# Conditioned attention on one core: reads of the probabilities right behind their put, output projections 24 to 27 held for the last unit, first z normalised ahead of the vectors

## What was changed

SyncE issues the four reads of the probabilities (`move_probs(s)`) directly behind their put, in the same unit, ahead of the store and the puts of z2 and z. The output projections 24 (HELD) to 27 leave the loop and are laid between the steps of unit 31; the loop ends at unit 30, and what followed is written out for each engine. Unit 31's probabilities go to tiles of their own (`last_probs`, in z) and its y to `bank_t`; modulations 25 and 26 are on VectorE instead of ScalarE, and sequence 27 is turned on TensorE. At the start VectorE normalises the first four z ahead of the copies of the vectors, whose transpose now goes to `score[1]`. Calls in the loop are otherwise the same; what is left out below is banks, indices and conditions renamed or dropped to match.

```diff
         last_probsT = [v[0][:, h, :] for h in range(HPT)]
...
         z_banks = [bank_t, bank_y, score[2], score[3]]
-        h_banks = [score[0], score[1], score[2], score[3]]
-        o_banks = [bank_a, bank_t, bank_y, bank_b]
+
+        HELD = SEQS - 2 * GB
+        o_banks = dict(zip(range(HELD, SEQS), (bank_a, bank_b, bank_y, bank_a, bank_b, bank_y, bank_t, bank_a)))
 
         def part(n):
 
             return n % 2 if n < SEQS - GB else (n - 2) % 4
+
+        def hpart(n):
+
+            return n % 2 if n < HELD else n % 4
 
         ident_done, consts_done = sem("ident_done"), sem("consts_done")
...
         def within(m):
             return 0 <= m < SEQS
 
+        def y_bank(s):
+            return bank_t if s == LAST else bank_y
+
 
...
-            for s in range(SEQS + 3):
-                if within(s - 1) and s - 1 < LAST:
-                    move_probs(s - 1)
-                if 0 <= s - 5 < SEQS - GB:
+            for s in range(LAST - 1):
...
                     load_mask_parts(s // KT + 1)
-                if GB <= s - 3 < SEQS:
+                if GB <= s - 3:
                     load_res(s - 3)
-                if s < LAST:
-                    put_probs(s)
+                put_probs(s)
+                move_probs(s)
                 if s - 6 >= 0:
                     store(s - 6)
-                if 0 <= s - 4 < SEQS - GB:
+                if 0 <= s - 4:
                     put_z2(s - 4)
                 if ZD <= s + 7 < SEQS:
                     put_z(s + 7)
-            for n in range(SEQS - GB + 1, SEQS):
+
+            move_z2(LAST - 6)
+            load_res(LAST - 4)
+            put_z2(LAST - 5)
+            move_z2(LAST - 5)
+            put_probs(LAST - 1)
+            move_probs(LAST - 1)
+            for n in range(HELD, SEQS - GB):
+                store(n)
+                load_res(n + GB)
+            for n in range(SEQS - GB, SEQS):
                 store(n)
             for b in range(GB):
                 sp.wait_ge(stored[b], 16 * G)
...
+            for s in range(LAST):
+                scores(s)
                 if s == 0:
                     pe.wait_ge(v_added, 1)
                     project_v(2, bank_a)
...
                     pe.wait_ge(v_added, min(s + 4, SEQS))
                     project("k", s + 1)
-                if s == LAST:
-                    pe.wait_ge(out_added, s - 6)
-                    project_out(s - 6, bank_a)
-                    pe.wait_ge(pair_kept, LAST)
-                    turn_last_probs(0, bank_t)
-                    pe.wait_ge(k_kept, SEQS)
-                    turn_last_probs(1, bank_b)
-                    turn_last_probs(2, score[0])
                 if within(s - 1):
                     if s >= 2:
...
                     pe.wait_ge(zT_done, s + 5)
                     project_v(s + 4, bank_b)
 
+
+            scores(LAST)
+            pe.wait_ge(pair_kept, LAST - 1)
+            turn_probs(LAST - 1, 3)
+            turn_z2(HELD + 3, bank_b)
+            project_out(HELD, o_banks[HELD])
+            turn_last_probs(0)
+            pe.wait_ge(u_done, HELD + 4)
+            project_out(HELD + 1, o_banks[HELD + 1], 0, 6)
+            pe.wait_ge(y_done, LAST - 1)
+            weigh(LAST - 1)
+            turn_last_probs(1)
+            turn_last_probs(2)
+            turn_last_probs(3)
+            turn_y(LAST - 1)
+            project_out(HELD + 1, o_banks[HELD + 1], 6, 3)
+            weigh(LAST)
+            project_out(HELD + 1, o_banks[HELD + 1], 9, 3)
+            pe.wait_ge(y_done, LAST)
+            project_out(HELD + 2, o_banks[HELD + 2], 0, 4)
+            turn_y(LAST)
+            project_out(HELD + 2, o_banks[HELD + 2], 4, 8)
+            pe.wait_ge(out_added, HELD + 1)
+            project_out(HELD + 3, o_banks[HELD + 3], 0, 6)
+            turn_z2(SEQS - GB, score[0])
+            project_out(HELD + 3, o_banks[HELD + 3], 6, 6)
+            for i in range(1, GB):
+                turn_z2(SEQS - GB + i, score[i])
             for n in range(SEQS - GB, SEQS):
-                turn_z2(n, h_banks[n % GB])
-            project_out(SEQS - 5, bank_b)
-            for n in range(SEQS - GB, SEQS):
-                if o_banks[n % GB] is bank_a:
-                    pe.wait_ge(out_added, SEQS - 5)
-                if o_banks[n % GB] is bank_b:
-                    pe.wait_ge(out_added, SEQS - 4)
-                project_out(n, o_banks[n % GB])
+                if o_banks[n] is bank_t:
+                    pe.wait_ge(y_done, SEQS)
+                else:
+
+                    pe.wait_ge(out_added, n - 3 + 1 if n < LAST else n - 4 + 1)
+                project_out(n, o_banks[n])
 
 
         @block.scalar
...
                 sc.wait_ge(max_done, HPT * s + h + 1)
-                if s == LAST and h == 0:
-                    sc.wait_ge(p_put, 16 * LAST)
-                into = score[h] if s < LAST and h < MOVED else probs[h]
+                into = last_probs[h] if s == LAST else score[h] if h < MOVED else probs[h]
                 for b in range(GB):
                     c = h * GB + b
...
+                keep_k(s + 1)
                 if within(s - 1):
                     keep_y(s - 1)
                 if s == 2:
                 if within(s - 5):
                     if s == 5:
                         sc.wait_ge(mod_step, 5)
-                    modulate_moved(s - 5)
+                    if s - 5 <= HELD:
+                        modulate_moved(s - 5)
                     tanh(s - 5)
-            keep_h(SEQS - 5)
+            keep_h(HELD + 1)
+
+            sc.wait_ge(h_split, HELD + 1)
+            tanh(HELD + 2)
+            keep_probs(LAST - 1)
+            for h in range(HPT):
+                exponentials(LAST, h)
+            sc.wait_ge(h_split, HELD + 2)
+            tanh(HELD + 3)
+            keep_y(LAST - 1)
+            keep_h(HELD + 2)
+            keep_y(LAST)
+            keep_h(HELD + 3)
             tanh(SEQS - 4)
+            keep_h(SEQS - 4)
             tanh(SEQS - 3)
-            keep_h(SEQS - 4)
-            sc.wait_ge(h_split, SEQS - 5)
+            keep_h(SEQS - 3)
+            sc.wait_ge(h_split, HELD + 3)
             tanh(SEQS - 2)
-            keep_h(SEQS - 3)
-            sc.wait_ge(h_split, SEQS - 4)
+            keep_h(SEQS - 2)
+            sc.wait_ge(h_split, HELD + 4)
             tanh(SEQS - 1)
-            keep_h(SEQS - 2)
             keep_h(SEQS - 1)
 
 
...
-            split_h(SEQS - 5)
+            split_h(HELD + 1)
+            bias_res(HELD + 2)
+            bias_res(HELD + 3)
+            split_h(HELD + 2)
+            split_h(HELD + 3)
+            power(SEQS - GB, GB, var2, var2_done, rstd2, rstd2_done)
+            bias_res(SEQS - 4)
             split_h(SEQS - 4)
-            bias_res(SEQS - 4)
             bias_res(SEQS - 3)
             split_h(SEQS - 3)
+            split_h(SEQS - 2)
             bias_res(SEQS - 2)
-            split_h(SEQS - 2)
             split_h(SEQS - 1)
             bias_res(SEQS - 1)
...
                 V.transpose(z2_blocks.rearrange("p c k n -> p k c n"), y[(n // GB) % 2][:, n % GB, :].rearrange("p (k c n) -> p k c n", k=KT, c=HPT)).then_inc(z2_blocked, 1)
 
             def modulate(n, bank):
-                ve.wait_ge(z2_turned, n - (SEQS - GB) + 1)
+                ve.wait_ge(z2_turned, n - (HELD + 3) + 1)
                 for k in range(KT):
                     last = V.tensor_scalar(u_half[part(n)][:, k * P:(k + 1) * P], bank[:, k * P:(k + 1) * P], mod_tab[:, k, n:n + 1],
                                            mod_tab[:, KT + k, n:n + 1], ALU.mult, ALU.add)
+                last.then_inc(u_done, 1)
+
+            def modulate_moved(n):
+
+                ve.wait_ge(u_done, n)
+                ve.wait_ge(z2_moved, 64 * (n + 1))
+                for k in range(KT):
+                    last = V.tensor_scalar(u_half[part(n)][:, k * P:(k + 1) * P].rearrange("p (a n) -> p a n", a=GB), z2_turns[n % 2][:, :, k, :],
+                                           mod_tab[:, k, n:n + 1], mod_tab[:, KT + k, n:n + 1], ALU.mult, ALU.add)
                 last.then_inc(u_done, 1)
 
             def silu(n):
...
 
             stats_z(0, GB)
+            for m in range(GB):
+                normalise_z(m)
             ve.wait_ge(vec_turned, 1)
-            V.tensor_copy(vec_cols[:, :], bank_t[:, 0:64]).then_inc(vec_kept, 1)
+            V.tensor_copy(vec_cols[:, :], score[1][:, 0:64]).then_inc(vec_kept, 1)
             ve.wait_ge(vec_kept, 1)
             V.tensor_copy(norm_b_rep[:, :, :], vec_cols[:, C_NB:C_NB + KT].unsqueeze(2).broadcast_to([P, KT, HD])).then_inc(nbrep_done, 1)
-            for m in range(GB):
-                normalise_z(m)
             V.tensor_copy(mask_tab[:, :], vec_cols[:, C_MASK:C_MASK + SEQS]).then_inc(consts_done, 1)
 
...
+                maxima(s, 3)
                 if s + 5 < ZD:
                     split_z(s + 5, bank_y)
                 elif within(s + 5):
                     split_moved_z(s + 5)
-                if s < LAST:
```

(127 more changed lines are left out.)

## The computation

```python
# x: 32 x 128 x 512, cond: 32 x 1024, 16 heads of 32, all float32
xn = layer_norm(x, norm_w, norm_b)
q = (xn @ q_w + q_b).reshape(B, T, 16, 32)      # k, v the same way
att = einsum('bnhl,bmhl->bnmh', q, k) + (1 - mask) * -1e6
att = softmax(att, axis=2)
y = einsum('bnmh,bmhl->bnhl', att, v * mask).reshape(B, T, 512)
scale, shift = split(silu(cond) @ emb_w + emb_b)
h = layer_norm(y, sb_norm_w, sb_norm_b) * (1 + scale) + shift
out = x + silu(h) @ out_w + out_b
```

## Baseline

| | |
|---|---|
| time, median of 3 runs | 559.12 us |
| profiled execution | 560.12 us, span 558.3 us |
| TensorE (PE) busy | 510.3 us, 91% |
| VectorE (DVE), ScalarE (ACT), GpSimd (POOL) busy | 400.4, 364.1, 155.3 us |
| 300 to 400 us: PE, DVE, ACT busy | 97.33, 78.21, 76.60 us, granted clock 1.00 |
| 500 to 515, 515 to 530, 530 to 545, 545 to 558 us: PE busy | 11.66, 8.47, 11.67, 9.81 us |
| the same four: granted clock | 0.77, 0.84, 0.70, 1.00 |

### One profiled run, no edit

How to read it: one execution, slowest core, us unless ns; L and a number is a source line. 1 busy time by engine, 2 the same in 40 slices (tenths; PEclk the granted TensorE clock), 3 DMA queues, 4 the chain that set the end, 5 groups by cost and what they waited for, 6 DMA issues and landing times.

```text
span 558.3 us, 11808 instructions
## 1 busy us (share of the span) xinstructions
PE 510.3 (91%) x4143; PEld 391.8 (70%) x4143; DVE 400.4 (72%) x888; ACT 364.1 (65%) x1382; POOL 155.3 (28%) x149
## 2 busy tenths in 40 slices
PE   1998999989999999999999999999999999897577
PEld 1676776767777677777777777767776777666455
DVE  5755768688877777777778878777777666665393
ACT  1715576557776777778776777677777777676430
POOL 3121111032323222333324332222242222211145
PEclk9899999999999999999999999999999999997869
DMA  8743476446676777677776777577767566565213
GB/s 244 261 152 108 151 256 206 132 127 197 211 236 205 235 227 233 207 229 245 246 242 172 233 238 235 198 234 232 208 206 211 190 188 189 154 207 150 76 39 113
DMA packets 75922, 109.19 MB, mean 196 GB/s; under 512 B 8456, under 2 KB 48968, under 8 KB 75864
## 3 DMA queue, kind: packets, MB, share of 16 engines
q1 hardware_dynamic: 75592, 108.34, 62.2%
q0 software_dynamic: 160, 0.07, 0.1%
q10 hardware_dynamic: 112, 0.03, 0.0%
HBM read 63.01 MB, written 45.40 MB: 194 GB/s over the span
## 4 chain that ended last, share of the span: by engine, by line
PE 62%; ACT 18%; DVE 12%; POOL 3%; issue 3%; DMA 1%; ACTq 0%; DVEq 0%; POOLq 0%
PE bank_a L332 22%; PE bank_b L332 22%; ACT score L627 9%; PE score L391 4%; PE bank_y L434 4%; ACT probs L627 3%; PE bank_y L441 3%; PE bank_t L409 2%; DVE stats L900 2%; DVE y L892 2%; POOL rstd L744 1%; DVE y L913 1%; ACT q_T L598 1%; DVE late L930 1%; DMA yT<-in_mask_BxS_ff_dram 1%
## 5 line engine op out<-in xcount | busy, mean ns | idle before, releaser
L627 ACT ACTIVATE score<-score,neg_max 128x128 f32<-128x128 f32 x372 | 130.0, 369 | 0.4
L749 POOL TENSOR_TENSOR v<-v,mask_tab 128x512 f32<-128x512 f32 x32 | 33.4, 1045 | 230.9 <-DVE v L867 230.9
L656 ACT ACTIVATE hT_hi<-late 128x512 fp32r<-128x512 f32 x30 | 19.0, 632 | 108.0 <-DVE late L930 108.0
L627 ACT ACTIVATION_READ_ACCUMULATOR score<-score,neg_max 128x1 f32 x372 | 87.9, 236 | 0.0
L873 DVE TENSOR_REDUCE neg_max<-score 128x4 f32<-128x512 f32 x128 | 79.2, 677 | 3.9 <-PE score L400 3.9
L880 DVE STREAM_TRANSPOSE p_blocks<-score 128x512 f32<-128x512 f32 x93 | 65.8, 710 | 20.9 <-ACT score L627 20.6
L890 DVE RECIPROCAL rsum<-exp_sum 128x16 f32<-128x16 f32 x32 | 8.1, 252 | 78.0 <-PE bank_y L441 78.0
L744 POOL TENSOR_TENSOR rstd<-var,minus_half 128x1 f32<-128x1 f32 (+1 forms) x37 | 25.0, 680 | 114.4 <-DVE var L908 64.9
L332 PE MATMUL bank_a<-wo_hi,hT_hi 128*128 128x512 f32 x108 | 49.5, 459 | 7.4 <-POOL hT_lo L780 7.4
L332 PE MATMUL bank_a<-zT_hi,wq_hi 128*128 128x512 f32 x128 | 54.1, 423 | 0.2 <-DVE res L935 0.2
L776 POOL TENSOR_TENSOR res<-res,o_bias 128x512 f32<-128x512 f32 x32 | 52.1, 1630 | 0.4 <-DMA res<-in_x_dram 0.4
(11 more groups left out here) (182 smaller groups left out, 1213.5 us busy)
## 6 DMA issues: line engine op xcount, KB each, us to landing
p_dram<-p_blocks SPq DMA_DIRECT2D x31, 768.0 KB, 4.1
p_turns<-p_dram SPq DMA_DIRECT2D x124, 192.0 KB, 3.4
late<-z_dram SPq DMA_DIRECT2D x152, 64.0 KB, 3.1
z<-in_x_dram SPq DMA_DIRECT2D x32, 256.0 KB, 2.8
res<-in_x_dram SPq DMA_DIRECT2D x32, 256.0 KB, 3.0
out_dram<-res SPq DMA_DIRECT2D x32, 256.0 KB, 2.0
z_dram<-late SPq DMA_DIRECT2D x28, 256.0 KB, 2.0
z_dram<-z_blocks SPq DMA_DIRECT2D x20, 256.0 KB, 2.0
```

What stands on the lines that cost most here:

```text
L627: last = act_fn(into[:, cols], score[h][:, cols], ACT.Exp, bias=neg_max[:, s % 2, c:c + 1], accum_out=exp_sum[:, s % 2, c:c + 1])
L656: act_fn(hT_hi[part(n)][:, :, :], act[part(n)].rearrange("p (k n) -> p k n", k=KT), ACT.Copy).then_inc(hhi_done, 1)
L749: nc.gpsimd.tensor_tensor(mine, mine, mask_tab[:, m:m + 1].broadcast_to([P, D]), ALU.mult).then_inc(v_masked, 1)
```

## On the chip

The edit cost 4.8% of the run time.

The changed kernel takes 586.35 us (median of 4 runs, 583.54 to 587.37) against 559.08 us for the kernel before in the same runs: ratio 1.0485, 95% interval 1.0443 to 1.0527. It is 27 us slower; 547 us was predicted. The profiled execution's span is 581.7 us, at a granted clock of 0.976.

What follows compares the result with a forecast made beforehand. TensorE was taken to set the pace in the steady part, with the tail as main gain. 559.1 less 9 (tail), 3 (earlier reads) and 0.5 (head) gave 546.6 us; predicted 547 us, range 541 to 554.

Steps and rivals of the forecast that it cites:

- reading the probabilities sooner: Steady units: reads could go near 372.5 us instead of 374.71, some 2.2 us sooner; counted as 3 us saved.
- the wait of the weighting: TensorE, 300 to 400 us: waits for the turned probabilities, 6.6 us in 6 waits, longest 2.1; should vanish.
- strongest risk: DMA queue held until the put lands, about 1 us later each unit; with crowded VectorE 566 us; slower 0.04.
- ScalarE's and VectorE's loop: Steady units: maxima, exponentials and turning of y nearly as long as TensorE's work, taking back some of the gain.
- Its bound of about 1%: Steady part, 300 to 400 us: TensorE busy 97.33 of 100, so at most about 1% can come out.
- The tail: After the last unit's probabilities: y turned back at about 520 us instead of 529.00; net 9 us saved, the main term.
- The head: Start of the kernel: first z transposes, at 11.87 us, about 1 us sooner; 0.5 us counted.
- the crowding of VectorE: VectorE takes over three modulations and gets crowded; in the 566 us case this eats the tail's gain.

Runs made afterwards that it cites:

- both landings filled: Changed kernel with z's reads moved behind the put of the probabilities and the loads of x, mask and residual ahead of z2's reads: 550.41 us, ratio 0.9827.

## Looking back

### Why the prediction was wrong

The forecast was 547 us; 586.35 us was measured, 27 us slower than before. The main cause is the place of the probabilities' reads in the order in which SyncE issues all transfers: directly behind their put, they make SyncE wait until the put has landed, and everything behind them starts later. With the reads alone put back to the start of the next unit the changed kernel takes 550.05 us, 36.3 us less, and with that move alone the kernel before takes 590.73 us instead of 559.63.

**The step that failed: reading the probabilities sooner was counted as 3 us saved, and the queue's wait was left out of the sum.** The prediction set the time at which the reads could go against the wait of the weighting that they would end. It named the other side, a queue held until the put lands, as its strongest risk, but took it at about 1 us, perhaps 0.5 us a unit, and gave slower 4 in 100; 1.9 us a unit was measured, over 18 units. (Its 566 us for that case does not come out of its terms either: 546.6 + 30 x 0.5 + the tail's 9 is 570.6.) The whole ring should have been added up: SyncE's next put comes only after everything ahead of it, each wait included. In the changed kernel's trace one turn is 4.9 us from the put to the reads, 2.3 us of reads and store, 4.3 us from the put of z2 to its reads, and 5.2 us of reads and loads, 16.7 us, over the 15.1 us in which the engines did a unit before. Over units 6 to 24 (a unit is one quarter of the heads of four sequences, 32 in all), 34.5 us were lost that way (306.9 us against 272.4), and none from 24 to 29, where only the first unit still puts z and the ring is shorter. Before, other waits and work covered both landings: the reads were issued 6.34 to 9.73 us behind their put in units 6 to 24 (the prediction had read the shortest), when it had landed (4.1 us), and the reads of z2 behind 1.8 us of the reads of the probabilities.

**A second term of that step was not seen: the early reads lengthen the next landing.** The put of z2, now just behind 768 KB of reads and the store, lands in 4.2 us against 2.0, and with the reads put back again in 2.0. In the exposed ring this is 2.2 us a unit, about as much as the loss of 1.9 us; had it stayed at 2.0 us, the turn of 16.7 us would be near 14.5, an estimate. So the lengthening matters, but only where the queue waits for it. With as early reads, the reads of z moved into the first landing and the loads into the second, the kernel takes 550.41 us, though z2's put still lands in 3.6 us. How the loss splits between the order and the lengthening was not measured by itself; both come with the early reads. The Trainium skill, "DMA: Bandwidth & Descriptors", section "Queues, rings and completion order", says that a transfer's semaphore write lands only after every earlier write of the same DMA engine; the 4.2 us behind the reads against 2.0 us agree with that, though no run tells this from transfers that share the same engines. The same page of the Trainium skill, section "Anatomy of one DMA — SWDGE (gpsimd) path", has semaphore waits done on the issuing sequencer before dispatch; by that, a wait on a landing stops every later issue of that engine, and the trace agrees: no transfer starts on SyncE between 340.86 and 345.36 us.

**The gain counted for it was not there either.** The wait that it was to end did end: TensorE's weighting waits 6.9 us for the turned probabilities with the reads put back, and has no such wait with both landings filled. But TensorE's next step, the turning back of y, then waits longer for ScalarE (waits with the reads put back, then with both landings filled: engine, line, waited for: us in total, times, longest):

```profile
PE bank_y L454 <- DMA p_turns<-p_dram: 6.9, 6, 1.8
PE bank_y L461 <- ACT yT L666: 9.1, 9, 2.2
```

```profile
PE bank_y L459 <- ACT yT L664: 17.9, 11, 3.7
```

The wait only changed its name. That ScalarE's and VectorE's loop bounds those units was the prediction's own reading, and no run changed that loop; it still left 3 us, and the runs show none (550.41 against 550.05 us). Its bound of about 1% was also not what its figures give: TensorE was idle for 2.67 of the 100 us.

**The tail went the way that was forecast, with less than the 9 us counted.** Head and tail together gave 9.6 us (559.63 to 550.05). Less the head's 1.5 us measured alone, or the 3.1 us by which the kernel with the reads put back leads at unit 29 (483.98 against 487.03), that leaves 6.5 to 8 us for the tail; the two profiled executions, 7.1 us apart, leave 4.0. No run had the tail alone, so 4 to 8 us is what the runs show. The step that was too large: the last y was to be turned back at about 520 us, 9 us sooner. With the reads put back it is turned at 523.23 us against 529.00, 5.8 us sooner, of which 3.05 us are the head's lead; from there to the end it takes 28.0 us against 29.3. The chain of that kernel ahead of it (start us, us, what):

```profile
501.31 3.07 DMA late<-z_dram
504.48 3.55 DVE late L969 x4
508.04 2.39 DVE neg_max L909 x4
...
523.23 0.45 PE bank_t L461 x4
```

The last unit's maxima start at 508.04 us, and before at 506.99, although the kernel led by 3 us at unit 29: they stand behind a modulation taken from ScalarE, which waits for z2's reads and lasts 3.55 us; the crowding of VectorE was named in the prediction, but not in this place.

**The head was undersized.** 0.5 us was counted; alone in the kernel before it gave 1.5 us (559.25 to 557.71, ratio 0.9976 with an interval of 0.9957 to 0.9996). The first z transposes start at 10.36 us instead of 11.87, 1.5 us sooner where about 1 was foreseen. A second gain was not: the first projection of q takes 2.91 us instead of 4.46, because it no longer runs partly at the lower clock (0.89 granted from 20 to 35 us before, 1.00 in the changed kernel). Together the first scores are 3.1 us sooner. In the kernel with the reads put back that lead is still 3.05 us at unit 29; in the profile of the head alone 1.5 us of it go in the first units, where a projection of v takes 4.61 us (granted clock 0.72 from 48 to 54 us) instead of 3.08 (1.00). The second gain is not certain: with the same head, but the vectors' transpose 1.1 us later, at 11.14 us, the kernel with both landings filled had the 4.45 us again, and its first scores started at 36.18 us, 0.4 us ahead of before.

### What to carry to other kernels

Where one engine issues all transfers in order, add up its ring as one would for a compute engine: every issue, and every wait for a landing that has nothing ahead of it. A read issued directly behind its put turns the landing into time of the whole queue; put independent issues in between, but only such as nobody waits for sooner (the reads of z here; with those of z2 moved there too, ScalarE waited 111.7 us for z2 and the kernel took 577.37 us). A wait that a shorter path ends is worth its time only if the next wait on that engine isn't the same loop again.

### What was not expected of the hardware

- The time of a small put depends on what was issued just ahead: 256 KB landed in 2.0 us, behind 768 KB of reads and a store in 4.2 us, with the loads moved as well in 3.6 us. The store of the outputs did the same, 2.0 to 4.1 us.
- The projection of 12 matmuls at the head took 4.46 us in the kernel before (granted clock 0.62 over it) and 2.91 us in the changed kernel (1.00), so the 1.5 us taken out ahead of it were worth 3 us at that point. From 10 to 20 us TensorE was busy 7.31 us before and 9.84 us in the changed kernel; with both landings filled it was busy 7.71 us there, and the projection took 4.45 us at 0.62. The reverse happened 30 us later in the run with the head alone, where one projection lost 1.5 us to a lower clock, behind the same wait of TensorE (1.89 us) as in kernels that lost nothing (1.87 and 1.88 us).
